# First convolution on ScalarE and Pool, wider butterflies on VectorE, and the order of three steps

**Trace summary.** How to read it: one execution, slowest core, us unless ns; L and a number is a source line. 1 busy time by engine, 2 the same in 40 slices (tenths; PEclk the granted TensorE clock), 3 DMA queues, 4 the chain that set the end, 5 groups by cost and what they waited for, 6 DMA issues and landing times.

```text
span 2758.8 us, 46127 instructions
## 1 busy us (share of the span) xinstructions
PE 2566.6 (93%) x15952; PEld 2175.3 (79%) x15952; DVE 2264.5 (82%) x2601; ACT 1808.1 (66%) x3904; POOL 2047.3 (74%) x1698
## 2 busy tenths in 40 slices
PE   4788989999999999999999999999999999989986
PEld 2555557888888888888888888888888888878775
DVE  7898788889888888889888889898888889899321
ACT  1576667767777767777777767777777767755221
POOL 5576768788697988888697978888787979766222
PEclk8899999999999999999999999999999999999999
DMA  4454335666666665666666665766666655656686
GB/s 158 161 195 152 115 142 199 215 211 222 216 218 209 212 228 197 230 205 228 219 213 210 219 220 195 235 206 222 218 218 209 223 201 202 213 190 224 225 310 235
DMA packets 166919, 573.82 MB, mean 208 GB/s; under 512 B 17440, under 2 KB 19872, under 8 KB 133920
## 3 DMA queue, kind: packets, MB, share of 16 engines
q1 hardware_dynamic: 166688, 570.88, 60.0%
HBM read 536.74 MB, written 34.08 MB: 207 GB/s over the span
## 4 chain that ended last, share of the span: by engine, by line
PE 69%; DVE 14%; ACT 6%; issue 4%; DMA 3%; POOL 0%; POOLq 0%; DVEq 0%; ACTq 0%; SPq 0%
PE pF L614 19%; PE pM L555 12%; PE hT L542 12%; PE pD L627 9%; PE pM L594 8%; DVE h L1011 7%; DVE acc L1024 5%; DMA wug<-scratch_ug 2%; PE pM L565 2%; PE decay L614 2%; ACT decay L836 1%; PE pD L647 1%; PE hT L534 1%; ACT delta L818 1%; ACT L836 1%
## 5 line engine op out<-in xcount | busy, mean ns | idle before, releaser
L1011 DVE TENSOR_TENSOR_SCAN h<-decay,dbx 128x512 f32<-128x512 f32 x1024 | 1202.4, 1206 | 160.0 <-ACT decay L836 157.2
L1199 POOL TENSOR_TENSOR dbx<-u,bb 128x2048 f32<-128x2048 f32 (+1 forms) x272 | 1177.3, 4329 | 43.0 <-DVE h L1011 41.4
L836 ACT ACTIVATE decay<-delta,a_neg 128x255 f32<-128x255 f32 x2048 | 877.1, 469 | 338.8 <-DVE h L1011 333.5
L614 PE MATMUL pF<-fxT_hi,wug 128*128 128x256 f32 x3840 | 752.4, 289 | 4.7 <-DMA wug<-scratch_ug 2.6
L1024 DVE SCALAR_TENSOR_TENSOR acc<-hT,bcT,acc 128x1024 f32<-128x1024 f32 x480 | 609.4, 1270 | 110.6 <-PE hT L542 108.1
L614 PEld LDWEIGHTS pF<-fxT_hi,wug 128*128 128x128 f32 x3840 | 618.1, 192 | 7.0 <-DMA wug<-scratch_ug 4.3
L542 PEld LDWEIGHTS hT<-ident,h 128*128 128x128 f32 x4096 | 470.1, 140 | 180.1 <-issue 126.3
L542 PE MATMUL hT<-ident,h 128*128 128x128 f32 x4096 | 533.6, 273 | 60.9 <-DVE acc L1024 48.1
L614 PE MATMUL pF<-fxT_lo,wug 128*128 128x256 f32 x1920 | 545.0, 284 | 0.0
L555 PE MATMUL pM<-xnT,w_in 128*128 128x256 f32 x2048 | 493.5, 385 | 19.3 <-DMA w_in<-in_W_in 5.2
L555 PEld LDWEIGHTS pM<-xnT,w_in 128*128 128x128 f32 x2048 | 375.6, 193 | 67.9 <-issue 8.7
(11 more groups left out here) (147 smaller groups left out, 2584.4 us busy)
## 6 DMA issues: line engine op xcount, KB each, us to landing
wug<-scratch_ug SPq DMA_DIRECT2D x256, 1024.0 KB, 4.8
wd<-scratch_wd SPq DMA_DIRECT2D x256, 512.0 KB, 4.2
w_in<-in_W_in SPq DMA_DIRECT2D x256, 256.0 KB, 2.9
bb<-scratch_bc SPq DMA_DIRECT2D x128, 256.0 KB, 4.7
xb<-in_hidden_states SPq DMA_DIRECT2D x16, 512.0 KB, 5.1
xr<-in_hidden_states SPq DMA_DIRECT2D x16, 512.0 KB, 6.0
out<-xr SPq DMA_DIRECT2D x16, 512.0 KB, 3.9
had_down<-in_W_down SPq DMA_DIRECT2D x2, 2048.0 KB, 12.5
```

Of the source, the lines that this page charges most:

```text
L614: mm = pe.matmul(gate_up_bank(no)[:, which, :], wug[no % 2][:, 2 * which + a, kt, :], fxT[b][:, kt, :], start=(kt == 0 and i == 0), stop=( ...
L836: e = act.activation(da[q % 2][:, i, 1:], delta[c % 2][:, dt, 1:], ACT.Exp, scale=a_neg[:, dt, n:n + 1])
L1011: dve.tensor_tensor_scan(row(h[n % 2][:, tiles, :]), row(da[q % 2][:, :, :]), row(dbx[n % 2][:, tiles, :]), 0.0, ALU.mult, ALU.add).then_i ...
L1199: pool.tensor_tensor(dbx[n % 2][:, tiles, :], u[:, tiles, :], rows, ALU.mult).then_inc(done if restarts(c) else prod_done, 1)
```

**Old kernel.**

| | before |
|---|---|
| median of three runs | 2761.99 us |
| the profiled execution's own time | 2760.57 us |
| its span in the trace | 2758.8 us |
| TensorE, matmul, busy | 2566.6 us (93%) |
| VectorE busy | 2264.5 us (82%) |
| Pool busy | 2047.3 us (74%) |
| ScalarE busy | 1808.1 us (66%) |
| granted clock, first two of 40 slices, then | 0.8, 0.8, then 0.9 or more |
| dt pairs of chunk 0 leave PSUM at | 83.60, 86.60, 89.61, 92.61 us |
| softplus of chunk 0 starts at | 94.76 us |

**Task.**

```python
proj = layernorm(x) @ W_in + b_in                   # 512 -> 2 x 1024
hidden, gate = split(proj)
conv_out = silu(causal_depthwise_conv(hidden, 4 taps) + conv_b)
dt_in, Bm, Cm = split(conv_out @ W_x)               # 128, 16, 16
delta = softplus(dt_in @ W_dt + b_dt)
h = exp(delta_t * A) * h + (delta_t * x_t) * B_t    # 16 states, along time
y = (sum over states of h * C_t + conv_out * d_param) * silu(gate)
x = x + layernorm(y @ W_out + b_out)
f = fwht(layernorm(x) * SU_ug) / 64
f = silu(f @ W_gate.T * s_gate) * (f @ W_up.T * s_up)
x = x + layernorm((fwht(f * SU_dp) / 64) @ W_down.T * s_down)
```

**Patch.** The convolution of chunk 0 is done as that of the other chunks: ScalarE multiplies by the taps, Pool adds. Pool does so ahead of its share of the butterflies, and VectorE's share grows from 352 to 416 of 512 columns. The last four of the eight weight pieces of the first projection get buffers of their own and are loaded ahead of W_down. dt pairs 1 and 2 of chunk 0 go to the two banks of the decays, whose column of zeros is therefore written later. In every chunk the first exponentials of the slot stand ahead of the evacuation of the turned x on ScalarE, and in slot 2 TensorE does the gate and up projection ahead of the turn of y.

```diff
@@ -46,6 +46,7 @@
         split = {"y_lo": first("had_y_lo", [P, KT, DM], F32R), "y_hi": first("had_y_hi", [P, KT, DM], F32R),
                  "x_hi": first("had_x_hi", [P, KT, DM], F32R), "x_lo": first("had_x_lo", [P, KT, DM], F32R)}
         pong = first("had_pong", [P, TILES, DM])
+        w_first = [first(f"w_first{i}", [P, KT, P]) for i in range(KT)]
     with ExitStack() as once:
         split["r_hi"] = first("had_r_hi", [P, KT, DM], F32R)
         split["r_lo"] = first("had_r_lo", [P, KT, DM], F32R)
@@ -77,6 +78,7 @@
         h = [sb(f"h{i}", [P, DT, T]) for i in range(2)]
         acc[0] = sb("acc0", [P, TB, DI])
         gate = sb("gate", [P, DT, T])
+        delta = {1: sb("delta1", [P, DT, T])}
 
         w_x = sb("w_x", [P, DT, DTR + 2 * NST])
         w_dt = sb("w_dt", [P, DI])
@@ -106,7 +108,7 @@
         hid = sb("hid", [P, DT, HALO + T])
         tap = [sb(f"tap{i}", [P, HALO, T]) for i in range(2)]
         conv = [sb(f"conv{i}", [P, DT, T]) for i in range(2)]
-        delta = [sb(f"delta{i}", [P, DT, T]) for i in range(2)]
+        delta[0] = sb("delta0", [P, DT, T])
         u = sb("u", [P, DT, T])
         dt_rows = sb("dt_rows", [P, TB, DTR])
         dtin = sb("dtin", [P, T])
@@ -150,7 +152,7 @@
         NLOAD, NLATE = 11, 3
         w_out_in = sem("w_out_in"); down_in = [sem("down_in0"), sem("down_in1")]; wscale_in = sem("wscale_in")
         had_loaded = [sem(f"had_loaded{i}") for i in range(len(had_in))]
-        had_setup = sem("had_setup"); first_tap = sem("first_tap"); turned_dve = sem("turned_dve"); turned_pool = sem("turned_pool")
+        had_setup = sem("had_setup"); w_first_in = sem("w_first_in"); turned_dve = sem("turned_dve"); turned_pool = sem("turned_pool")
         had_mm = sem("had_mm"); had_hi = sem("had_hi"); had_lo = sem("had_lo")
         had_stored = {name: sem(f"had_stored_{name}") for name in split}
         sp_passed, dve_passed, pool_passed = (sem(f"{e}_passed") for e in ("sp", "dve", "pool"))
@@ -167,7 +169,7 @@
         M_DELTA = [("rows", 0), ("turn", 0)] + [("dt", i) for i in range(4)]
         M_SEQ = [(kind, 0, i) for kind, i in M_AFTER_FRONT + M_DELTA]
         T_SEQ = [("x", 0, 0)]
-        PIECES = [("hid", 0, dt) for dt in range(DT)]
+        PIECES = [("hid", 0, dt) for dt in range(DT - len(w_first))]
         for c in range(LAST + 1):
             cur, front, back, ff = chunk(c), chunk(c + 1), chunk(c - 1), chunk(c - 2)
             if front is not None:
@@ -196,6 +198,10 @@
         T_NO = {use: i for i, use in enumerate(T_SEQ)}
         PIECE_NO = {use: i for i, use in enumerate(PIECES)}
 
+        def dt_bank(j, pair):
+
+            return da[pair - 1] if j == 0 and pair in (1, 2) else pM
+
         def gate_up_bank(no):
 
             return da[0] if no >= SPARE and no % 2 else pF
@@ -293,7 +299,7 @@
                         if o % KT == KT - 1:
                             HAD_STORE[divmod(SLOTS * c + k + 2, SLOTS)].append(o // KT)
                             HAD_LOAD[at] += UG_GROUPS[2:4] if o // KT == KT else next_in(o // KT) if o // KT in UG_GROUPS else []
-        DVE_COLS = 352
+        DVE_COLS = 416
 
         def scale_down(eng, i, cols, done):
             tiles = slice(TILES // 2 * i, TILES // 2 * (i + 1))
@@ -420,15 +426,15 @@
                     sp.dma_start(dst, src).then_inc(loaded, 16)
                 load_pieces("hid", 0, 0)
                 load_pieces("hid", 0, 1)
+                for i in range(len(w_first)):
+                    sp.dma_start(w_first[i][:, :, :], W["W_in"][DT - len(w_first) + i, :, :, :]).then_inc(w_first_in, 16)
                 sp.dma_start(wscale[:, :, :], W["Wscale_dp"].rearrange("(a b n) -> a b n", a=1, b=1).broadcast_to([P, 1, DM])).then_inc(wscale_in, 16)
                 load_down(0)
                 for dst, src in ((w_x[:, :, :], W["W_x"].rearrange("(k p) n -> p k n", p=P)), (w_dt[:, :], W["W_dt"]),
                                  (b_out[:, :], W["b_out"].rearrange("(a n) -> a n", a=1).broadcast_to([P, DM]))):
                     sp.dma_start(dst, src).then_inc(loaded_late, 16)
-                load_pieces("hid", 0, 2)
                 load_x(1)
                 load_down(1)
-                load_pieces("hid", 0, 3)
                 load_had(0)
                 load_pieces("hid", 1, 0)
                 store_bc(0)
@@ -503,7 +509,15 @@
                 else:
                     pe.wait_ge(acc_done, NST * TB * j + i + 1)
 
+            def piece(kind, j, dt):
+                if j == 0 and kind == "hid" and dt >= DT - len(w_first):
+                    return w_first[dt - DT + len(w_first)]
+                return w_in[PIECE_NO[kind, j, dt] % RING]
+
             def wait_piece(kind, j, dt):
+                if j == 0 and kind == "hid" and dt >= DT - len(w_first):
+                    pe.wait_ge(w_first_in, 16 * len(w_first))
+                    return w_first[dt - DT + len(w_first)]
                 no = PIECE_NO[kind, j, dt]
                 pe.wait_ge(w_piece[no % RING], 16 * (no // RING + 1))
                 return w_in[no % RING]
@@ -550,8 +564,9 @@
                         if kind == "hid" and pair == 0:
                             pe.wait_ge(xT_evac, j + 1)
                     if kt == 0:
-                        wait_piece(kind, j, 2 * pair + a)
-                    w = w_in[PIECE_NO[kind, j, 2 * pair + a] % RING]
+                        w = wait_piece(kind, j, 2 * pair + a)
+                    else:
+                        w = piece(kind, j, 2 * pair + a)
                     mm = pe.matmul(pM[:, a, :], w[:, kt, :], xnT[j % 2][:, kt, :], start=(kt == 0), stop=(kt == KT - 1))
                     if i == 2 * KT - 1:
                         mm.then_inc(m_filled, 1)
@@ -575,10 +590,11 @@
                 mm.then_inc(m_filled, 1)
 
             def dt_proj(j, pair):
-                begin_m(("dt", j, pair))
+                if dt_bank(j, pair) is pM:
+                    begin_m(("dt", j, pair) if j or pair < 3 else ("dt", 0, 1))
                 for a in range(2):
                     dt = 2 * pair + a
-                    mm = pe.matmul(pM[:, a, :], w_dt[:, dt * P:(dt + 1) * P], dtin[:, :], start=True, stop=True)
+                    mm = pe.matmul(dt_bank(j, pair)[:, a, :], w_dt[:, dt * P:(dt + 1) * P], dtin[:, :], start=True, stop=True)
                 mm.then_inc(m_filled, 1)
 
             def out_proj(j, steps):
@@ -676,10 +692,10 @@
                         turn_h(back, NST - 1, 1)
                     return
                 if k in (2, 3):
+                    if ff is not None and k == 2:
+                        up_gate(ff, 0)
                     if back is not None:
                         turn_y(back, k - 2)
-                    if ff is not None and k == 2:
-                        up_gate(ff, 0)
                     if front is not None and k == 3:
                         in_proj("hid", front, *PE_HID[3])
                     if cur is not None:
@@ -810,7 +826,7 @@
                 full(("dt", j, pair))
                 for a in range(2):
                     dt = 2 * pair + a
-                    e = act.activation(delta[j % 2][:, dt, :], pM[:, a, :], ACT.Identity, bias=b_dt[:, dt:dt + 1])
+                    e = act.activation(delta[j % 2][:, dt, :], dt_bank(j, pair)[:, a, :], ACT.Identity, bias=b_dt[:, dt:dt + 1])
                 e.then_inc(m_evac, 1)
 
             def softplus(j):
@@ -875,10 +891,10 @@
 
             def slot(c, k, cur, front, back, ff, fold):
                 n, s = divmod(k, 2)
+                if cur is not None:
+                    exps(cur, n, (2 * s, 2 * s + 1))
                 if k == 0 and front is not None:
                     xT(front)
-                if cur is not None:
-                    exps(cur, n, (2 * s, 2 * s + 1))
                 for o in HAD_EVAC.get((c, k), ()):
                     had_high(o)
                 if k == 0:
@@ -939,6 +955,8 @@
                 xT(0)
                 for pair in range(4):
                     hidden(0, pair)
+                    for dt in (2 * pair, 2 * pair + 1):
+                        conv_taps(0, dt)
                 conv_silu(0)
                 for o in range(2):
                     had_high(o)
@@ -1054,24 +1072,6 @@
                     dve.wait_ge(had_stored[f"{SETS[g]}_lo"], 16 * split_use(g))
                 dve.scalar_tensor_tensor(split_row("lo", o), bank_tiles(o), had_scale(o), split_row("hi", o).bitcast(F32),
                                          ALU.mult, ALU.subtract).then_inc(had_lo, 1)
-
-            def conv_first(pair):
-
-                dve.wait_ge(m_evac, M_NO["hid", 0, pair] + 1)
-                if pair == 0:
-                    dve.wait_ge(halo_done, 1)
-                tiles = (2 * pair, 2 * pair + 1)
-                for dt in tiles:
-                    dve.tensor_scalar(conv[0][:, dt, :], hid[:, dt, HALO:], taps[:, dt, HALO:HALO + 1], b_conv[:, dt:dt + 1],
-                                      ALU.mult, ALU.add).then_inc(first_tap, 1)
```

(28 more changed lines are left out.)

**Outcome.** The kernel now needs 1.1% more time.

The changed kernel takes 2794.77 us (median of four runs, 2793.02 to 2797.97) against 2762.03 us before: ratio of the runs 1.0114, 95% interval 1.0101 to 1.0128. By the medians it is 32.7 us slower (1.0119 of before).

The account below looks back on a forecast made before the run. It took TensorE to be nearly full in the later chunks, which move with the first scan. 2762 us less 8 for the start and 6 for 15 chunks gave 2748 us, between 2733 and 2761.

Parts of the forecast that it names:

- a gain of 0.4 us a chunk: Steady chunks, TensorE: the gain counted from exponentials ahead of x and the swap at slot 2, 6 us in 15 chunks.
- The wait for the skip: Slot 2, after the swap: the next turn of h waits for the skip, 1.63 us, which the gate matmuls had covered.
- The bad end that the forecast named: Swap leaves 1.6 us open in 15 chunks, Pool's additions end no sooner: 2762 + 24 - 14 = 2772 us; slower 0.07.
- The convolution: Ahead of chunk 0: additions take turns with butterflies, about 2.6 us a pair; done at about 66 us, some 6 us sooner.
- The rest of the start: Ahead of chunk 0: first scan some 8 us sooner, and the later chunks move with it.
- the three banks for dt: Ahead of chunk 0: they take out some 3 us of the four 3.0 us steps.
- what is left of the lead after the last butterflies: VectorE's and Pool's summed work hardly falls, so the last butterfly takes part back; first scan still some 8 us sooner.
- The exponentials ahead of x: Each chunk boundary: VectorE idles 4.22 us for exponentials behind the turn of x; with them ahead, scans start about 2.8 us sooner.

**Why the prediction was wrong.**

The forecast was 2748 us, 14 us faster; measured were 2794.77 us, 32.7 us slower.

**The cause.** In slot 2 TensorE now does the gate and up projection ahead of the turn of y. (To turn is to transpose on TensorE, into the PSUM bank hT.) That projection writes the PSUM bank pF, which the last feed-forward tile of the chunk before has just used, and VectorE empties it late: in slot 1 it first does the low part of the turned f, a scan and an addition to acc, then silu and prod, the product of the gate and up halves, which reads pF last. Before, the turn of y, which waits for the same addition to acc, stood ahead of the projection and covered that. With the swap, TensorE waits 2.25 us for prod, and then 1.84 us for the skip (VectorE's addition of conv times d_param to the turned y, which empties hT), since nothing is left between the turn of y and the next turn of h; the 1.47 us for acc go. With the swap undone the kernel took 2755.77 us, 39.0 us less than the changed kernel; the swap alone, put into the kernel before, made it 2805.20 us. The steady chunk is 154.16 us with the swap undone (154.18 us before) and 157.05 us with it, 2.9 us more, and the wait for prod stands 14 times in the trace after. With the swap kept and VectorE's prod moved ahead of its scan, the chunk is 154.53 us and the kernel 2759.85 us: 2.5 of the 2.9 us are the wait for prod, and the other 0.37 us are 1.84 - 1.47.

**The step that failed.** The forecast said that the swap "fills the 1.47 us ahead of the turn of y, but the next turn of h now waits for the skip", and counted a gain of 0.4 us a chunk, 6 us in all. The wait for the skip was named rightly: 1.84 us stand against 1.6 us forecast. But the forecast took the projection to be ready as soon as it was moved forward, and put the wait for its output bank at nothing, without a reason; that wait was worth 2.5 us a chunk. The projection's own wait on prod stands in its code, and the trace of before shows it:

```profile
1337.18 1.04 PE L542 MATMUL hT<-ident,h 128*128 128x128 f32 x8
...
1339.90 0.42 DVE L1048 TENSOR_TENSOR prod<-pF,prod 128x256 f32<-128x256 f32 x1
...
1340.50 0.37 PE L614 MATMUL pF<-fxT_hi,wug 128*128 128x256 f32 x1
```

prod ends at 1340.32 us, while TensorE has done the turn of h, and would be ready for the moved projection, at 1338.22 us: 2.1 us could be read off.

The 0.4 us a chunk have no working behind them either: by the forecast's own two figures, 1.47 us filled and 1.63 us opened, the swap gains nothing, and without the wait for the bank the chunk was 0.35 us longer than before (154.53 against 154.18 us). The bad end that the forecast named, 2772 us, held only the skip's wait, and it takes off the 14 us of gain that its own words say are missing; without them it would be 2786 us, still below the 2794.77 us measured.

**The convolution.** Right: forecast at about 66 us, on the ground that Pool's additions take turns with VectorE's butterflies; measured at 65.78 us (72.57 us before). From 23 to 60 us VectorE did 14 instructions with two SBUF inputs (12 butterflies of 416 columns, 2 scalings), and 14 of Pool's 24 additions took 2.25 to 3.99 us each; the other ten took 0.72 to 0.73 us, one of them, at 36.76 us, beside VectorE's statistics of x, which have one input. The Trainium skill says in "SBUF — State Buffer", section "Who interferes with whom", that a VectorE instruction with two inputs in SBUF contends with a Pool instruction that reads SBUF, and that the port pair they share is an exclusive lock. This case's trace agrees: a Pool butterfly of 0.99 us took 4.25 us beside a VectorE one of 4.42 us.

**The rest of the start.** The first scan was forecast 8 us sooner and came 4.3 us sooner. delta was ready 12.6 us sooner (softplus at 82.16 against 94.76 us): 6.8 us from the convolution and 6.4 us from the three banks for dt, which the forecast put at some 3 us (the last pair leaves PSUM 2.59 us after the first, 9.01 us before), less 0.6 us between the two. But Pool, which now does its butterflies after the additions, was free for its first instruction of chunk 0 only at 93.61 us, 3.1 us sooner than before (96.75 us). The term that was too large is what is left of the lead after the last butterflies. At the end nothing of it was measured: with the start alone changed, the kernel took 2763.16 us, ratio 0.9999 (0.9986 to 1.0012). Its trace keeps a lead of 5.0 us until the last evacuation of x and loses it behind that, at a granted clock of 0.95 against 0.97 in the last 338 us. The kernel with only the swap undone has the same start; its trace too loses lead there, from 9.2 us at the last evacuation of x to 5.7 us at the end, at a clock of 0.96. These are single executions, and whether the new start has to do with that stretch stays open.

**The exponentials ahead of x.** The forecast saw that VectorE would start its scans sooner, and it did: the 4.22 us of idling are gone. For the later chunks the gain is none, 154.16 us a chunk with either order: TensorE waits 43.4 us for VectorE in 11 chunks with either, so that it has no use for the earlier scans. A lead of 4.3 us was there by the evacuation of x of chunk 4 and stayed; with this order the kernel was 7.4 us faster by the medians (2755.77 against 2763.16 us), with overlapping runs. Which wait the first chunks save stays open.

**What to carry to other kernels.**

When an instruction is moved forward on an in-order engine, look up every wait it carries, that for its output bank as well as those for its inputs, and compare the time at which each is met with the time at which the engine would now arrive. Ask too what the moved work covered where it stood. Here TensorE set the pace of the steady chunks: a wait put in its way came back in every chunk, while 4.22 us of idling taken from VectorE were worth nothing in them.

**What the runs showed of the hardware that was not expected.**

A steady chunk takes the same time to within some 0.01 us from one chunk to the next (x evacuated at 1173.71, 1327.89 and 1482.08 us before), so that an edit's worth of 0.37 us a chunk can be read from a single trace, while the whole runs of one kernel spread over 5 to 15 us. The same row in two neighbouring chunks is the sharper measure; here of the changed kernel:

```profile
1333.34 1.03 ACT L766 ACTIVATE xnT<-hT 128x1024 f32<-128x1024 f32 x1 [3.36 <-PE hT L530]
...
1490.38 1.03 ACT L766 ACTIVATE xnT<-hT 128x1024 f32<-128x1024 f32 x1 [3.36 <-PE hT L530]
```

One wait of TensorE costs slightly more than its record says: the 2.25 us for prod were worth 2.5 us a chunk (157.04 - 154.54). The record counts it from the end of the turn of h, 1.04 us after that begins. Without a wait, in the kernel with prod moved ahead, the projection begins 0.79 us after the turn of h does (1332.47 and 1333.26 us), and with it 3.29 us after (1342.62 and 1345.91 us): 2.50 us more. So a wait of TensorE is better read from start to start.
